# A graph network kernel: TensorE's groups signal by a drain in place of their last matmul

**Profiler page.** How to read it: one execution, slowest core, us unless ns; L and a number is a source line. 1 busy time by engine, 2 the same in 40 slices (tenths; PEclk the granted TensorE clock), 3 DMA queues, 4 the chain that set the end, 5 groups by cost and what they waited for, 6 DMA issues and landing times.

```text
span 6112.1 us, 84333 instructions
## 1 busy us (share of the span) xinstructions
PE 3161.1 (52%) x20404; PEld 2807.1 (46%) x20405; DVE 2694.9 (44%) x8095; ACT 720.4 (12%) x1742; POOL 2778.5 (45%) x2911
## 2 busy tenths in 40 slices
PE   0000688886444544445200541567555588756666
PEld 0000688885444444444100520454444488655555
DVE  5100466665333433336200692463555566644443
ACT  0000111112001110011000100351000000310101
POOL 3677444444666456661576005102555500055652
PEclk9999866666666666666655555897555589877776
DMA  5332333343222222223433502536555534122222
GB/s 193 86 77 72 100 104 104 104 107 77 64 63 64 51 70 64 63 64 68 139 107 95 108 1 69 121 90 178 145 146 145 138 106 126 37 70 73 73 73 47
DMA packets 625001, 562.67 MB, mean 92 GB/s; under 512 B 234267, under 2 KB 520568, under 8 KB 624760
## 3 DMA queue, kind: packets, MB, share of 16 engines
q0 software_dynamic: 99328, 211.51, 14.6%
q1 hardware_dynamic: 385592, 227.67, 13.2%
q10 hardware_dynamic: 139968, 122.20, 7.5%
HBM read 417.01 MB, written 144.06 MB: 92 GB/s over the span
## 4 chain that ended last, share of the span: by engine, by line
another core or an unknown queue 27%; PE 25%; issue 21%; DVE 12%; DVEq 5%; POOL 5%; DMA 3%; ACT 1%; SPq 1%; ACTq 0%; POOLq 0%
POOL arena L851 4%; PE ps L1957 4%; DVE HA L867 3%; PE ps L2283 3%; PE ps L2128 2%; PE ps L1979 2%; PE ps L2150 2%; PE ps L1990 2%; DVEq L290 2%; PE ps L1977 2%; DVE oh L867 2%; DVEq L867 1%; DVE mraw L867 1%; DVE arena L867 1%
## 5 line engine op out<-in xcount | busy, mean ns | idle before, releaser
L821 POOL DMA_INDIRECT ring<-table_gine,idx x1248 | 1180.5, 946 | 993.8 <-DVE mraw L867 507.7
L867 DVE TENSOR_TENSOR mraw<-ps,ring 128x512 f32<-128x512 f32 x416 | 286.5, 689 | 1052.8 <-remote 746.2
L821 POOL DMA_INDIRECT ring<-table_msg,idx x416 | 396.4, 953 | 759.6 <-DMA table_msg<-arena 501.1
L1990 PE MATMUL ps<-oh,msg 128*128 128x128 f32 x1664 | 353.6, 381 | 655.7 <-DVE HA L867 358.4
L851 POOL DMA_INDIRECT arena<-table_keys_values,idx x416 | 396.7, 954 | 629.9 <-DVEq L188 362.7
L1990 PEld LDWEIGHTS ps<-oh,msg 128*128 128x128 f32 x1664 | 318.8, 285 | 679.2 <-DVE HA L867 573.6
L1957 PE MATMUL ps<-wt,ear 65*128 65x128 f32 x2496 | 497.8, 365 | 127.4 <-DVE mraw L867 94.1
L867 DVE TENSOR_TENSOR HA<-HA,ps 128x128 f32 (+1 forms) x1664 | 475.4, 286 | 161.6 <-DVE HA L867 79.5
L1957 PEld LDWEIGHTS ps<-wt,ear 65*128 65x128 f32 x2496 | 457.4, 274 | 149.0 <-DVE mraw L867 105.6
L807 POOL DMA_INDIRECT slot_records<-arena,slotr x400 | 390.6, 976 | 218.6 <-issue 137.3
L1653 ACT ACTIVATE msg<-mraw 128x512 f32<-128x512 f32 x416 | 261.9, 630 | 1838.0 <-DVE mraw L867 989.1
(11 more groups left out here) (383 smaller groups left out, 6577.8 us busy)
## 6 DMA issues: line engine op xcount, KB each, us to landing
ear<-edge_attr_T SPq DMA_DIRECT2D x312, 128.0 KB
ear<-slot_rows ACTq DMA_DIRECT2D x312, 128.0 KB
oh<-slot_rows ACTq DMA_DIRECT2D x104, 256.0 KB
slot_values<-arena SPq DMA_DIRECT2D x104, 256.0 KB
ring<-slot_values SPq DMA_DIRECT2D x104, 256.0 KB, 3.1
slot_records<-msg SPq DMA_DIRECT2D x32, 650.0 KB, 11.5
arena<-slot_records SPq DMA_DIRECT2D x104, 200.0 KB
edge_attr_T<-arena ACTq DMA_DIRECT2D x104, 192.0 KB
```

Source lines behind the costliest of these rows:

```text
L821: pool.indirect_dma_start(out=ring[:, k % 4, j, 0:width], out_offset=None, in_=table[:, :], in_offset=bass.IndirectOffsetOnAxis(ap=idx[:, ...
L867: return V.tensor_tensor(o, x, y, op)
L1990: ins = M.matmul(ps[:, 4 + t.s4, j * P:(j + 1) * P], msg[:, t.s4, j, 0:D], oh[:, t.s4, j, :], start=True, stop=True)
```

**Timings so far.**

| | before |
|---|---|
| median of 3 runs | 4833.59 us |
| lowest and highest | 4826.04 and 4858.38 us |
| span of the profiled execution | 6112.1 us |
| busy: PE / DVE / ACT / POOL | 52% / 44% / 12% / 45% |
| DMA, mean | 92 GB/s |

**Reference program.**

```python
# layer 0 (GINE), three passes
e = edge_attr @ We[l] + be[l]
m = relu(x[src] + e)
agg = segment_sum(m, dst)
x = layer_norm(relu(relu((x + agg) @ W1[l] + b1[l]) @ W2[l] + b2[l]))
# layer 1 (relational attention): softmax by destination and relation
e = Qn[tgt] @ a_q + Kn[src] @ a_k
h += segment_sum(where(mask, Vn[src] * attn, 0), tgt)
# layer 2 (transformer): scores, maximum by destination, softmax, sum
scores = (q_dst * kt).sum(-1) / sqrt(HD) * mu[:, edge_type].T
smax = segment_max(scores, dst)
agg = segment_sum(V[src] * w, dst)
# layer 3 (message passing)
h = relu(concat(x[src], x[dst], edge_attr) @ W1.T + b1)
agg = segment_sum(h @ W2.T + b2, dst)
```

**Patch.** In the eleven bodies below the semaphore is raised by a drain of TensorE that follows the group's last matmul, and no longer by that matmul. The loops of relational attention's values, of the segment sums and of the transformer's messages keep the old form.

```diff
@@ sums (GINE pass 1 and message passing)
                     for j in range(B):
                         x = rhs(t, j) if rhs else msg[:, t.s4, j, 0:w]
                         ins = M.matmul(out_of(t, j), oh[:, t.s4, j, :], x, start=True, stop=True)
-                    ins.then_inc(q["sums"], 1)
+                    pe.drain().then_inc(q["sums"], 1)
@@ edge_terms (all GINE passes)
-                ins.then_inc(qg["edge"], 1)
+                pe.drain().then_inc(qg["edge"], 1)
@@ keys_spread (sort)
-                ins.then_inc(qs["spread"], 1)
+                pe.drain().then_inc(qs["spread"], 1)
@@ moved (sort)
-                ins.then_inc(qs["moved"], 1)
+                pe.drain().then_inc(qs["moved"], 1)
@@ sums_T (GINE passes 2 and 3)
-                ins.then_inc(qg["sums"], 1)
+                pe.drain().then_inc(qg["sums"], 1)
@@ lookups
-                ins.then_inc(ql["node"], 1)
+                pe.drain().then_inc(ql["node"], 1)
@@ turn_scores (maxima)
-                M.transpose(ps[0:B * NHEAD, 4 + t.h, 0:P], small3[:, t.s4, 0:B * NHEAD], ident[:, :]).then_inc(qm["rows"], 1)
+                M.transpose(ps[0:B * NHEAD, 4 + t.h, 0:P], small3[:, t.s4, 0:B * NHEAD], ident[:, :])
+                pe.drain().then_inc(qm["rows"], 1)
@@ turn_maxima (maxima)
-                M.transpose(ps[:, 0, 0:B * NHEAD], sf[:, t.h, :], ident[0:B * NHEAD, 0:B * NHEAD]).then_inc(qm["back"], 1)
+                M.transpose(ps[:, 0, 0:B * NHEAD], sf[:, t.h, :], ident[0:B * NHEAD, 0:B * NHEAD])
+                pe.drain().then_inc(qm["back"], 1)
@@ max_lookups (maxima)
-                ins.then_inc(qm["node"], 1)
+                pe.drain().then_inc(qm["node"], 1)
@@ max_sums (maxima)
-                ins.then_inc(qm["sums"], 1)
+                pe.drain().then_inc(qm["sums"], 1)
@@ nd_mp (message passing)
-                ins.then_inc(qp["node"], 1)
+                pe.drain().then_inc(qp["node"], 1)
```

**Predicted.** GpSimd's row fetches were taken to pace most changed loops, and TensorE to be the busy engine in the first pass with its sort. 4834 + 25 = 4859 us; 4855 us was predicted, range 4785 to 4925 us.

**Outcome.** Run time went up by 12.5%.

The changed kernel takes 5446.6 us (median of 5 runs, 5408.8 to 5470.7) where the kernel before takes 4843.3 us (5 runs, 4826.0 to 4859.6): ratio 1.1245, 95% interval 1.1196 to 1.1294. It is 603 us slower.

The account below looks back on a forecast made before the run.

Parts of the forecast that it names:

- The step that put the price of a drain at 0.19 us: Between TensorE's groups: each drain costs the lost overlap, an estimated 0.19 us, or 0.16 us at the fast clock.
- The step that let a third of 79 us reach the path: First GINE pass with sort: 416 drains cost TensorE 79 us; 119 us idle, so about 25 us reach the path.
- The maxima loop was given 0 to 10 us: Maxima loop: four drains per batch but 260 us of TensorE idle time, so a loss of 0 to 10 us.
- GpSimd's pace of 5.0 us per batch: Most changed loops: GpSimd's row fetches take at least 5.0 us per batch of four, so 0.4 us of drains is absorbed.
- The way to a faster kernel that the prediction gave: Sort and maxima: drain signals earlier, chains shorten 0.2 us per step, about 4775 us; chance of over 1% faster 0.17.
- The second and third GINE passes absorbed their drains: Later GINE passes: drains cost 0.4 us in a batch of 5.0 us paced by row fetches, so they are absorbed.
- held to absorb its one drain: Lookup loop: TensorE is busy for 164 us of 640, so one drain per batch is absorbed.

Follow-up runs that it names:

- the undisturbed profile: Second profile of the kernel before, with no edit: time 4872.9 us, span 4871.1 us.

**Why the prediction was wrong.**

**Main cause.** The drains in the first GINE pass with its sort made TensorE idle for 0.2 to 0.4 us at each of four places in a batch, and with these gaps the granted clock of that loop fell from 1.00 (2.4 GHz) to 0.60, a mean in which 1.2 GHz has the larger part. The loop went from 498 to 932 us, 434 of the 536 us between the two profiled spans (4871 and 5407 us). With the drains in this loop alone the kernel took 5279 us against 4840 us. That the clock is the larger part is shown by a kernel with the same four drains and 3328 added matmuls in that loop: the clock stayed at 0.99, the loop took 795 us in place of 962, and the kernel 5110 us, 160 to 170 us less with more work. By the starts of their groups the added matmuls take 0.45 us of TensorE's time at each of the four places, 189 us in 104 batches; without them this loop would take an estimated 795 - 189 = 606 us. So some 350 of the 962 us went with the clock.

**Which property of the gaps lets the clock fall stays open.** The kernel before has one gap of 0.3 to 1.0 us in each batch of this loop and stays at 1.00, and with one drain per batch the loop stays at 0.98. With four drains it falls. Whether it is the number of the gaps or that the same matmuls are spread over more time was not told apart; that the drain instruction by itself does it is out, since the added matmuls brought the clock back with all drains in place.

**How the 434 us split.** At the fast clock a batch with four drains took 6.1 us in the mean, read from the fast stretches of three kernels that had them, and without drains 5.0 us. So the drains' stall alone would have cost about 104 x 1.2 = 120 us (6.14 - 4.96 us, unrounded), and the clock's fall about 434 - 120 = 310 us. This is an estimate from batch lengths, since no run held the clock fixed without other work; the loop of 606 us worked out above, with four drains at the fast clock, gives 606 - 498 = 108 us for the stall.

**The step that put the price of a drain at 0.19 us, the overlap lost, was mis-sized.** The overlap is lost, but an idle gap of about 0.3 us comes on top. At the slow clock in both kernels, a batch of the sort went from 7.73 us (the starts of two L1947 groups in the first profile of the kernel before, below) to 9.95 us: 2.2 us for four drains, 0.55 us each; with the mean of 10.1 us it is 0.6 us each. That is three times the prediction's price.

```profile
1258.46 1.91 PE L1947 MATMUL ps<-msg,oh 128*128 128x128 f32 x8
1260.16 2.07 PE L1957 MATMUL ps<-wt,ear 65*128 65x128 f32 x8
1262.03 1.92 PE L1977 MATMUL ps<-arena 128*96 128x128 f32 x8
1263.74 1.71 PE L1979 MATMUL ps<-arena 128*128 128x4 f32 x8
1265.30 1.09 PE L1967 MATMUL ps<-ident,small 128*128 128x128 f32 x4
1266.19 1.92 PE L1947 MATMUL ps<-msg,oh 128*128 128x128 f32 x8
```

The Trainium skill, "TensorE: Matmul & The Clock Gate", section "Step-by-step: what each phase is for", says that the sequencer does not wait for one matmul's drain through the array, so that it overlaps the next one's fill. The trace agrees: without drains a group starts under the tail of the one before (1260.16 lies before 1258.46 + 1.91). With them it starts 0.2 to 0.4 us after the modelled end.

**The step that let a third of 79 us reach the path failed most.** The prediction took 25 us for the sort's loop, from 79 us of drains and the idle time that TensorE had; the loop lost 434 us. That step took the clock as given. The loop before stood at the fast clock, with TensorE busy for 432 of 498 us, and it needs that clock: its batch of 5.0 us would be 7.7 us at the slow one. A sum that only adds gaps can't see this. One drain per batch left the loop at 498 us and clock 0.98; four took it to 0.54 in the run with them alone. The Trainium skill, "TensorE: Matmul & The Clock Gate", section "A second HAM failure mode: psum-queue depth-cycling", describes, for another kernel, short idle times between groups of matmuls that let the clock swing between its two levels. This trace agrees for the sort loop: 1.00 without the drains' gaps, 0.60 with them, 0.99 with them and more matmuls.

**The profile of before was read past its fault.** It had a span of 6112 us for a kernel timed at 4834 us, and stretches in which no engine started anything. The prediction used its 651 busy of 770 us, with 119 us of slack; the undisturbed profile has 432 of 498 us, with 66. The clock of 0.70 in that row hid that the loop in its timed runs is one at the fast clock.

**The maxima loop was given 0 to 10 us and cost 104 us.** Its 260 us of idle time were taken as slack. In the undisturbed profile it is 137 of 527 us, and much of it is waits for other engines (85 us for VectorE ahead of the maxima's sums alone). With drains in that loop alone the kernel took 4944 us. GpSimd's pace of 5.0 us per batch did hide part, as the prediction argued for most loops; but four handovers, each in a chain between TensorE, VectorE and ScalarE, took the batch to 6.1 us. The clock was 0.50 with and without them; whether the later signal or the held-up TensorE weighs more was not tried. The four drains added 2.2 us to the spacing inside bursts (3.99 us from one sums group to the next before, 4501.61 to 4505.60 us of the first profile, and 6.2 us after), and only 1.0 us of it stuck out over that pace.

**A later signal has no weight in the sort's loop.** With the signal left on the last matmul of its four groups and a bare drain behind it, the kernel took 5235 us, within 1 per cent of the 5279 us with signalling drains there. The way to a faster kernel that the prediction gave, an earlier signal by the drain, was not seen in any run.

**What held, and what is left over.** The second and third GINE passes absorbed their drains (1080 us together before, with the stage between them, and 1079 after), and the message passing loop nearly (520 and 525 us); the lookup loop, held to absorb its one drain, lost 21 us (254 to 275 us). The sort alone gives +440 us and the maxima alone +104 us; of the remaining 603 - 544 = 59 us the lookups' 21 us are seen in the two profiles. The rest stays open. Two loops vary from run to run by that much: the sort's with four drains took 932 us in one profile and 962 us in another, and the loop of the transformer's messages, which the change does not touch, took 325 to 367 us in the undisturbed profiles, 367 in the kernel before's and 351 in the changed one's.

**What to carry to other kernels.**

Where TensorE's groups follow one another closely, a drain between them cost about 0.3 us of idle time and the overlap of two groups, 0.55 to 0.6 us in all at the slow clock, and in the sort's loop it cost this whether or not it carried the signal. Where a loop keeps pace only at TensorE's fast clock, ask first whether the gaps that a change opens let the clock fall, for this cost more here (about 310 us) than the gaps themselves (about 120 us); TensorE's mean busy share does not tell, but a trial with added matmuls does. And compare a profile's span with the timed runs before a loop's length, slack or clock is taken from it.

**What was not expected of the hardware.**

Added work made a kernel faster by 169 us, as above. TensorE can be busy by the records for 796 of 932 us (85 per cent) and still stand mostly at the slow clock, while the undrained loop with 432 of 498 us (87 per cent) stands at the fast one: busy time stretches with the slow clock, so this share says little.

Four gaps per batch did not bring the slow clock at once. In the changed kernel the sort's loop ran at the fast clock from 666 to 717 us, first with gaps of mostly 0.23 us and 5.7 us per batch; from 699 us on gaps of 0.2 to 0.5 us stand between the groups and batches take 6.1 to 6.6 us. At 717 us the clock fell briefly, and at 738 us for long. The lines show the first group of four of these batches:

```profile
693.30 1.13 PE L1947 MATMUL ps<-msg,oh 128*128 128x128 f32 x8 [0.23 <-issue]
699.28 1.15 PE L1947 MATMUL ps<-msg,oh 128*128 128x128 f32 x8 [0.53 <-issue]
705.85 1.15 PE L1947 MATMUL ps<-msg,oh 128*128 128x128 f32 x8 [0.49 <-issue]
718.51 2.07 PE L1947 MATMUL ps<-msg,oh 128*128 128x128 f32 x8 [0.32 <-DVE HA L867]
```

The clock column has a blind stretch at its start. In the changed kernel it reads 1.00 here, though eight-record groups take 2.04 us, the length that they have at the slow clock:

```profile
640.00:660.00 20.00, 18.16 (x78) 16.24 (x77) 9.52 (x27) 2.44 (x4) 11.04 (x12) 1.00 0.38 103
```

```profile
646.82 2.04 PE L1957 MATMUL ps<-wt,ear 65*128 65x128 f32 x8 [0.23 <-issue]
663.87 2.05 PE L1947 MATMUL ps<-msg,oh 128*128 128x128 f32 x8 [0.23 <-ACT msg L1653]
666.15 1.13 PE L1957 MATMUL ps<-wt,ear 65*128 65x128 f32 x8 [0.23 <-issue]
```

The first record of the granted clock in this trace lies at 666 us, where the groups shorten, and the column shows 1.00 for the time ahead of it. So the loop ran its first 57 us at the slow clock (without drains its first 14 us), and the true clock share of the changed kernel's sort loop is an estimated 0.57 and not 0.60. The Trainium skill, "TensorE: Matmul & The Clock Gate", section "Seeing it yourself", warns that the recorded clock events can be unreliable. In this stretch of the trace they are not: at 666, 717 and 738 us the recorded changes and the groups' durations fall together. Only the time ahead of the first record misleads, and there group durations are the surer sign.
